# Indirect gathers in three free-running stretches with short GpSimd operations between them, and a layer's first gathered sums taken one batch later

## The edit

Three things. The 16 gathers of a batch no longer wait for TensorE's tiles; instead GpSimd runs two small operations, each waited for, ahead of gathers 0, 5 and 10. The edge lists have four buffers instead of two and are loaded one batch earlier. In layers 1 and 2 the first batch's gathered sums are taken after the second quarter of the next batch, and its `conv` moves to the third quarter and the end of that batch; a batch's 16 gathers now count on one semaphore.

```diff
-    PACE = 12
+    LISTED = 4
+    PAUSES = [0, 5, 10]
...
-            s = g % 2
-            if g >= 2:
-                for h in range(FAR):
-                    engine.wait_ge(far_landed[s][h], g // 2 * J * DMA)
-            if g >= BATCHES + 2:
-                engine.wait_ge(masked, far_group(g - 2, FAR - 1) + 1)
+            s = g % LISTED
+            before = g - LISTED
+            if before >= 0:
+                engine.wait_ge(far_landed[before % 2], (before // 2 + 1) * FAR * J * DMA)
+            if before >= BATCHES:
+                engine.wait_ge(masked, far_group(before, FAR - 1) + 1)
...
+            rests = [0]
+
+            def rest():
+
+                for k in range(2):
+                    nc.gpsimd.tensor_scalar(attr_stage[:, 2:4, :], attr_stage[:, 0:2, :], 1.0, None, ALU.mult
+                                            ).then_inc(rested, 1)
+                    rests[0] += 1
+                    pool.wait_ge(rested, rests[0])
 
             def gather_batch(g):
-                for h in range(FAR):
-                    for j in range(J):
-                        i = (h * J + j) // 2
-                        if g % BATCHES and j % 2 == 0:
-
-                            pool.wait_ge(paced, (g - 1 - BATCHES) * FAR * J // 2 + i + 1)
-                        gather_rows(g, h, j)
+                for i in range(FAR * J):
+                    if i in PAUSES:
+                        rest()
+                    gather_rows(g, i // J, i % J)
...
             load_far(act, BATCHES + 1)
+            load_far(act, BATCHES + 2)
...
-                if g + 2 < ALL:
-                    load_far(act, g + 2)
+                if g + 3 < ALL:
+                    load_far(act, g + 3)
...
-                wide = nc.tensor.matmul(acc_ps(g), parts[0:L, layer % 2, t, 0:2, :].rearrange("p k d -> p (k d)"),
-                                        blocks[0:L, g % 2, t, :], start=(t == 0), stop=False)
-                if layer and t % PACE == 0 and t // PACE < FAR * J // 2:
-                    wide.then_inc(paced, 1)
+                nc.tensor.matmul(acc_ps(g), parts[0:L, layer % 2, t, 0:2, :].rearrange("p k d -> p (k d)"),
+                                 blocks[0:L, g % 2, t, :], start=(t == 0), stop=False)
...
-                pe.wait_ge(far_landed[g % 2][h], (g // 2 + 1) * J * DMA)
+                pe.wait_ge(far_landed[g % 2], (g // 2 + 1) * FAR * J * DMA)
...
-                    if q == 3:
-                        for h in range(FAR):
-                            sum_far(g, h)
+
                     if g % BATCHES == 0:
                         if q == 0:
                             conv(g - 1, range(T))
+                    elif g % BATCHES == 1:
+                        if q == 0:
+                            turn_h(g - 1)
+                        elif q == 1:
+                            for h in range(FAR):
+                                sum_far(g - 1, h)
+                        elif q == 2:
+                            conv(g - 1, [0, 1])
                     elif q == 0:
                         turn_h(g - 1)
                     elif q == 1:
                         conv(g - 1, [0, 1])
                     elif q == 2:
                         conv(g - 1, [2, 3])
+                if g % BATCHES == 1:
+                    conv(g - 1, [2, 3])
+                if g % BATCHES:
+                    for h in range(FAR):
+                        sum_far(g, h)
```

More of the change, by code:

```diff
@@ L117, in gnn_kernel @@
         far_masks = sb("far_masks", [P, 2, FAR, J, GW], bf16)
-        far_src = sb("far_src", [P, 2, FAR, J], i32)
-        far_dst = sb("far_dst", [P, 2, FAR, J], i32)
+        far_src = sb("far_src", [P, LISTED, FAR, J], i32)
+        far_dst = sb("far_dst", [P, LISTED, FAR, J], i32)
         w_src = [sb(f"w_src{n}", [2 * D, D]) for n in range(LAYERS)]
@@ L214, in gnn_kernel @@
         w_loaded = sem("w_loaded")
-        far_src_loaded = [sem(f"far_src_loaded{k}") for k in range(2)]
-        far_dst_loaded = [sem(f"far_dst_loaded{k}") for k in range(2)]
-        far_landed = [[sem(f"far_landed{k}_{h}") for h in range(FAR)] for k in range(2)]
+        far_src_loaded = [sem(f"far_src_loaded{k}") for k in range(LISTED)]
+        far_dst_loaded = [sem(f"far_dst_loaded{k}") for k in range(LISTED)]
+        far_landed = [sem(f"far_landed{k}") for k in range(2)]
         parts_stored = [sem(f"parts_stored{n}") for n in range(LAYERS)]
@@ L226, in gnn_kernel @@
         far_summed = sem("far_summed")
-        paced = sem("paced")
+        rested = sem("rested")
         attr_kept = sem("attr_kept")
@@ L667, in gather_rows @@
                 if h == 0 and j == 0:
-                    pool.wait_ge(far_src_loaded[g % 2], (g // 2 + 1) * FAR * DMA)
+                    pool.wait_ge(far_src_loaded[g % LISTED], (g // LISTED + 1) * FAR * DMA)
                     if g % BATCHES <= 1:
@@ L675, in gather_rows @@
                     far_rows[:, g % 2, h, j, :], None, parts_d[layer],
-                    bass.IndirectOffsetOnAxis(ap=far_src[:, g % 2, h, j:j + 1], axis=0)).then_inc(far_landed[g % 2][h], DMA)
-            def gather_batch(g):
-                for h in range(FAR):
-                    for j in range(J):
-                        i = (h * J + j) // 2
-                        if g % BATCHES and j % 2 == 0:
-                            pool.wait_ge(paced, (g - 1 - BATCHES) * FAR * J // 2 + i + 1)
-                        gather_rows(g, h, j)
+                    bass.IndirectOffsetOnAxis(ap=far_src[:, g % LISTED, h, j:j + 1], axis=0)).then_inc(far_landed[g % 2], DMA)
+            rests = [0]
[5 more added lines that the diff above has]
+                    pool.wait_ge(rested, rests[0])
+            def gather_batch(g):
+                for i in range(FAR * J):
+                    if i in PAUSES:
+                        rest()
+                    gather_rows(g, i // J, i % J)
             def split_attr(n):
@@ L926, in make_far_masks @@
             def make_far_masks(g):
-                dve.wait_ge(far_dst_loaded[g % 2], loads_of(g) * FAR * DMA)
+                dve.wait_ge(far_dst_loaded[g % LISTED], ((g - BATCHES) // LISTED + 1) * FAR * DMA)
                 for h in range(FAR):
@@ L932, in make_far_masks @@
                         out=far_masks[:, g % 2, h, :, :],
-                        in0=far_dst[:, g % 2, h, :].rearrange("p (j a) -> p j a", a=1).to_broadcast([P, J, GW]),
+                        in0=far_dst[:, g % LISTED, h, :].rearrange("p (j a) -> p j a", a=1).to_broadcast([P, J, GW]),
                         scalar=float((g % BATCHES * PER_BATCH + PER_BATCH - FAR + h) * GW - 1),
```

## What the kernel has to compute

```python
def conv(h, W, b):
    m = jnp.concatenate([h[dst], h[src], edge_attr], axis=1) @ W + b
    return jax.ops.segment_sum(m, dst, num_segments=n_nodes)
h = jax.nn.relu(conv(x, W1, b1))
h = jax.nn.relu(conv(h, W2, b2))
return conv(h, W3, b3)
...
x = _layernorm(x + _L0_gnn_ref(x, edge_attr_16, edge_index, ...), axis=-1)
```

## Baseline

| | |
|---|---|
| median of the timed runs | 3249.78 us |
| profiled execution, its own time | 3238.01 us |
| its span | 3236.1 us |
| TensorE matmul busy | 2847.1 us (88%) |
| GpSimd busy | 2070.6 us (64%) |
| mean granted TensorE clock | 0.972 |
| layer 0 with the building of blocks | until about 1640 us |
| DMA share, 1850 to 2450 us | 0.89 |

### Profiler output for the unedited kernel

How to read it: one execution, slowest core, us unless ns; L and a number is a source line. 1 busy time by engine, 2 the same in 40 slices (tenths; PEclk the granted TensorE clock), 3 DMA queues, 4 the chain that set the end, 5 groups by cost and what they waited for, 6 DMA issues and landing times. The chain is left out here.

```text
span 3236.1 us, 62503 instructions
## 1 busy us (share of the span) xinstructions
PE 2847.1 (88%) x22952; PEld 1703.6 (53%) x22952; DVE 1460.5 (45%) x3427; ACT 1247.8 (39%) x2139; POOL 2070.6 (64%) x2568
## 2 busy tenths in 40 slices
PE   0049999999999999999839999999998998998988
PEld 0025555555555555555526566565654655655655
DVE  5478878888888888888400011011010111111111
ACT  1058888888888888888200000000000000000000
POOL 2726888888888888888726565565546545454543
PEclk9989999999999999999969999999998999999999
DMA  2134353535354444444568898898988998997982
GB/s 53 34 74 148 103 159 103 159 105 160 103 156 108 144 117 130 132 121 141 157 150 207 213 215 213 211 214 213 214 199 183 210 206 177 210 210 174 211 180 63
DMA packets 338275, 508.15 MB, mean 157 GB/s; under 512 B 253775, under 2 KB 289750, under 8 KB 309850
## 3 DMA queue, kind: packets, MB, share of 16 engines
q1 hardware_dynamic: 183583, 289.68, 36.0%
q10 hardware_dynamic: 111192, 151.49, 17.6%
q0 software_dynamic: 43200, 62.97, 9.6%
HBM read 352.40 MB, written 151.51 MB: 156 GB/s over the span
## 5 line engine op out<-in xcount | busy, mean ns | idle before, releaser
L674 POOL DMA_INDIRECT far_rows<-parts,far_src x1200 | 1276.9, 1064 | 822.0 <-issue 743.2
L1087 PE MATMUL ps<-blocks,parts 125*128 125x400 fp8e4 x7500 | 1662.3, 336 | 3.5 <-ACT blocks L773 1.9
L773 ACT ACTIVATE blocks<-ps 125x505 fp8e4<-125x505 f32 x2000 | 1164.3, 733 | 193.8 <-PE ps L1068 186.3
L1087 PEld LDWEIGHTS ps<-blocks,parts 125*128 125x128 bf16 x7500 | 747.4, 101 | 449.6 <-issue 19.8
L1068 PE MATMUL ps<-is_key,is_low 128*125 128x505 bf16 x2000 | 766.4, 389 | 68.7 <-DVE is_key L904 62.6
L1097 PE MATMUL ps<-blocks,parts 125*64 125x400 fp8e4 x7500 | 726.5, 337 | 0.0
L904 DVE TENSOR_SCALAR is_key<-from_one,parts 128x500 bf16<-128x500 f16 x2000 | 684.8, 390 | 34.2 <-PE ps L1068 29.5
L968 DVE COPY z<-ps 125x256 f32<-125x256 f32 x75 | 31.8, 424 | 1362.7 <-PE ps L1151 1309.3
L1097 PEld LDWEIGHTS ps<-blocks,parts 125*64 125x64 bf16 x7500 | 388.4, 110 | 323.6 <-issue 166.0
L1068 PEld LDWEIGHTS ps<-is_key,is_low 128*125 128x125 bf16 x2000 | 273.6, 138 | 327.0 <-DVE is_key L904 149.1
L797 ACT COPY acc_sb<-ps 128x500 f32<-128x500 f32 x50 | 28.8, 575 | 916.7 <-POOL node_rows L711 552.8
(11 more groups left out here) (100 smaller groups left out, 1352.4 us busy)
## 6 DMA issues: line engine op xcount, KB each, us to landing
blocks<-counts SPq DMA_DIRECT2D x100, 1137.5 KB
counts<-blocks ACTq DMA_DIRECT2D x25, 4375.0 KB
blocks<-counts SPq DMA_DIRECT2D x100, 1050.0 KB
far_rows<-parts,far_src POOLq DMA_INDIRECT x1200
attr_stage<-in_edge_attr SPq DMA_DIRECT2D x250, 64.0 KB
blocks<-counts SPq DMA_DIRECT2D x100, 132.0 KB
counts<-blocks ACTq DMA_DIRECT2D x25, 507.8 KB
blocks<-counts SPq DMA_DIRECT2D x100, 121.9 KB
```

The source lines that it names most:

```text
L674: nc.gpsimd.indirect_dma_start(far_rows[:, g % 2, h, j, :], None, parts_d[layer], bass.IndirectOffsetOnAxis(ap=far_src[:, g % 2, h, j:j + ...
L773: nc.scalar.activation(blocks[0:L, b % 2, :, n * W:(n + 1) * W], build[0:L, c % BUILD, 0:COLS].rearrange("p (t w) -> p t w", w=W), ACT.Cop ...
L1087: wide = nc.tensor.matmul(acc_ps(g), parts[0:L, layer % 2, t, 0:2, :].rearrange("p k d -> p (k d)"), blocks[0:L, g % 2, t, :], start=(t == ...
```

## On the chip

The changed kernel takes 3272.21 us (median of 25 runs, 3250.89 to 3308.62), the kernel before 3252.12 us (25 runs, 3221.24 to 3292.64). The forecast was 3200 us. The profiled execution of the changed kernel took 3292.73 us (span 3290.9); it and the one of before (3238.01) lie toward opposite ends of their ranges, so a part of the 55 us between the two traces is chance.

The account below looks back on a forecast made before the run. TensorE was taken to set the pace in layers 1 and 2. From 3250 us, about three quarters of 64 us of stalls and 2 us at the layers' starts were subtracted, giving 3200 us; range 3172 to 3250.

Parts of the forecast that it names:

- Rests free ScalarE's issues, three quarters of 64 us come back: In layers 1 and 2, rests end most holds of ScalarE's issues, regaining about three quarters of TensorE's 64 us.
- The starts give 0 to 5 us: Layer 1 and 2 starts: TensorE's half-batch lead, limited by the second batch's gathers, gains 0 to 5 us.
- 40 us for 32, now plus rests: At the layers' starts, GpSimd needs 40 us to issue 32 gathers, plus rests, limiting TensorE's head start.
- GpSimd keeps up, 27.5 us against 29.6: In layer 1, GpSimd's gathers and small operations take 27.5 us a batch against TensorE's 29.6.
- The strongest way to the other side: Rests too short, release pauses gone; layer 1 stalls as often as layer 2; 3300 us; slower by over 2%: 0.10.

## Afterwards

### Why the prediction was wrong

**The main cause of the 0.76%: GpSimd's own pace at the starts of the layers.** There GpSimd issues the gathers of two to three batches, 32 to 48, one behind the other, and TensorE waits for them. A rest in that stretch, two operations of 0.865 us, is paid almost in full: at the start of layer 1 eight rests between 48 gathers cost 13.4 us. Leaving the rests out of a layer's first three batches alone brought the kernel from 1.0076 (1.005 to 1.0102) to 1.0021 (0.9984 to 1.0058) of the time before, some 18 us, as did leaving out all of them. The late sums (a layer's first gathered sums taken one batch later) aren't the cause: with the rests kept and the late sums undone it stayed at 1.0058, and the late sums put alone into the kernel before gave 1.0007. In the traces the two starts take 217.2 us and 221.7 us without those rests and 248.3 us with them, against 217.4 us before. What remains above 1 without rests (0.21%) has an interval that includes 1.

**"Rests free ScalarE's issues, three quarters of 64 us come back" (wrong).** This was the main term of the forecast, 48 of its 50 us, and it failed at its cause. I had read a hold of 17.7 us on ScalarE's issue of a small transfer beside a run of gathers, and seen it return 8 us after the last gather. In the changed kernel a hold of 26.8 us had three rests in it and ended while gathers went on. Layers 1 and 2 had 14 holds of more than 5 us (the last store of layer 0 aside), 170 us in all; with all rests left out there were 17, 168 us in all. With a quarter of the block loads left out there were none, the gathers and rests being the same, and with all of them loaded in smaller pieces there were 16. So the holds need DMA engines filled with block loads, and the row that I left unread was the DMA share: it is at 0.99 and 1.00 through the hold and falls as the issue returns (2605.7 us). Here are the stretches of the changed kernel around it:

```profile
2578.00:2596.00 18.00, 18.00 (x169) 10.63 (x167) 1.44 (x4) 0.00 (x0) 14.20 (x17) 1.00 0.99 204
2596.00:2604.00 8.00, 0.15 (x2) 0.00 (x0) 0.00 (x0) 0.00 (x0) 6.41 (x8) 0.78 1.00 193
2604.00:2608.00 4.00, 0.00 (x0) 0.00 (x0) 0.00 (x0) 0.57 (x1) 3.55 (x4) 0.50 0.58 130
2608.00:2616.00 8.00, 2.91 (x12) 2.33 (x13) 0.00 (x0) 0.57 (x1) 6.22 (x7) 0.50 0.38 83
```

The same was to be had from the trace before: its hold began at 2700.3 us, the issue returned at 2718.0 us, and ScalarE's next issue, held in its turn, at 2726.3 us, just where the DMA share drops.

```profile
2700.00:2718.00 18.00, 17.61 (x166) 10.29 (x164) 0.93 (x2) 0.00 (x0) 7.38 (x8) 1.00 0.92 206
2718.00:2726.00 8.00, 0.00 (x0) 0.00 (x0) 0.00 (x0) 0.57 (x1) 0.00 (x0) 0.72 0.76 204
2726.00:2734.00 8.00, 5.04 (x18) 3.25 (x19) 0.00 (x0) 0.57 (x1) 3.29 (x4) 0.50 0.21 40
```

Another hold of the trace before, from 3116.2 to 3140.3 us, shows it more plainly: the share is 0.98 until 3140 and 0.26 in the 7 us behind.

Full DMA engines aren't all of it. In the changed kernel the share is 0.90 in layer 1 and 0.84 in layer 2, and 13 of the 14 holds are in layer 2. There ScalarE issues a store of `out` and a load of `x`, 125 KB each, back to back, batch by batch, which layer 1 doesn't; no run changed that, so why the holds gather in layer 2 stays open.

**"The starts give 0 to 5 us" (wrong in sign: 30.9 us were lost in the traces).** Three things were missed. I wrote "40 us for 32, now plus rests" and then left the rests out of the sum; without any rests the two starts were 26.6 us shorter. Next, TensorE's head start isn't free: running half a batch ahead it frees two more quarters of blocks, whose loads go in ahead of the store of the last rows of layer 0, on which the first gather waits. SyncE's rows of load issues show it, first before (eight transfers, done issuing at 1646.4 us), then after (twelve, at 1650.7 us, when ScalarE's issue of the store at 1647.5 us was already held):

```profile
1625.29 21.15 SPq L559 DMA_DIRECT2D blocks<-counts  x8
```

```profile
1619.27 31.46 SPq L560 DMA_DIRECT2D blocks<-counts  x12
```

In all four traces with late sums and full, unsplit loads the first gather came 67.4 to 72.9 us after the end of batch 24, the last of layer 0, against 57.5 and 60.4 us without late sums, and 41.6 us with a quarter of the loads left out. The DMA share from 1665 to 1675 us tells it, 0.21 before and 0.87 after:

```profile
1665.00:1675.00 10.00, 0.00 (x0) 0.00 (x0) 0.00 (x0) 0.00 (x0) 2.09 (x3) 0.50 0.21 62
```

```profile
1665.00:1675.00 10.00, 0.00 (x0) 0.00 (x0) 0.31 (x1) 0.00 (x0) 0.00 (x0) 0.50 0.87 202
```

Last, the forecast ended with the second batch. GpSimd's debt went on into the third: `make_rows` comes after 48 gathers, as it did before, but 28.8 us later, counted from the end of batch 24; ScalarE waited for it, TensorE idled 12.05 us, and batch 27, the third of layer 1, took 46.5 us instead of 30.3. The part that was right is that the late sums alone bring next to nothing: 1.0007, with 7.2 us gained at layer 2's start and 11.4 us lost at layer 1's.

**"GpSimd keeps up, 27.5 us against 29.6" (right).** In the other 22 batches of a layer the rests cost nothing that could be told from noise (by the intervals of the two kernels without early rests, I estimate that up to some 17 us would not show); in one trace of the changed kernel 11 batches in a row take 29.6 to 29.7 us. A rest of two operations is 1.8 us, as estimated (1.5 to 1.6).

**"The strongest way to the other side: no pauses, so stalls in layer 1 too, 3300 us" (not what happened).** In the trace layer 1 had one stall from a held issue (21.4 us, at 2107 us), and the kernel without rests and releases was level with the kernel before within its interval. Each of the five traces with full loads and no tile releases has one such hold in layer 1, of 6.7 to 21.4 us, and the two with releases have none; but the kernel before loses its time there in small parts, and batches 28 to 49 took 661.7 us before and 666.3 after. Whether the tile releases by themselves are worth a few us stays open: no run had rests beside releases, or four lists with releases.

### What to carry to other kernels

Before an engine is made to pause, find the stretches in which its own pace is the critical path; here it was 6 batches of 50, and they paid all of what was measured. When an issue of a transfer is held, look at the DMA share and at what else is in flight before blaming the instruction stream next to it. Two things that stop together need one experiment that changes only one of them. And letting an engine run ahead also lets its loads run ahead, in front of whatever store the next stage waits for.

### What the runs showed of the hardware

The issue of a small transfer held ScalarE for 10 to 27 us six times in layers 1 and 2 of the changed kernel, while large loads of another queue filled the DMA engines; with a quarter of those loads left out no issue there took more than 2.5 us, beside the 8.9 us of the last store of layer 0. In the changed kernel between 2107 and 2128 us, in such a hold, the queues moved the following (packets, MB, share of 16 engines):

```profile
q1 hardware_dynamic: 451, 3.66, 76.1%
q0 software_dynamic: 383, 0.59, 17.5%
q10 hardware_dynamic: 512, 0.19, 4.7%
```

Packets of the block loads (q1, 8.1 KB each) and of ScalarE's queue (q10, 0.37 KB each) went through at about one to one here, so that the small ones got a twentieth of the bytes. The Trainium skill, page "DMA: Bandwidth & Descriptors", section "Queues, rings and completion order", says that each DMA engine goes round its queues packet by packet. These counts agree with that. Other stretches don't show equal turns: between 2579 and 2605 us, in the longest hold, the counts were 509 and 305, and from 1850 to 1900 us, without a hold, 1022 and 3914. A queue without work on an engine has no turn there, and the rows don't tell when that was, so no run here proves the rule. In the kernel with split loads, q1's packets were 2.2 KB on average (226.55 MB in 101125 packets), and the kernel was 1.2% faster than before though it moved the same bytes; the trace of that kernel, with 16 holds of more than 5 us left, doesn't settle how.

TensorE came out of a wait of 12.05 us at half clock: the granted clock was 0.97 from 1740 to 1755 us, 0.50 from 1755 to 1765 us with the end of the wait at 1761.0, 0.74 until 1770 and 1.00 after. That batch took 16.9 us more than 29.64.
